# Residual add of the attention output moved to DVE, mask tiles doubled, and a new order of work

**Profiler page.** How to read it: one execution, slowest core, us unless ns; L and a number is a source line. 1 busy time by engine, 2 the same in 40 slices (tenths; PEclk the granted TensorE clock), 3 DMA queues, 4 the chain that set the end, 5 groups by cost and what they waited for, 6 DMA issues and landing times. The chain is left out here.

```text
span 1631.4 us, 29997 instructions
## 1 busy us (share of the span) xinstructions
PE 1299.2 (80%) x9486; PEld 889.7 (55%) x9486; DVE 1074.0 (66%) x3044; ACT 979.0 (60%) x1878; POOL 722.7 (44%) x886
## 2 busy tenths in 40 slices
PE   5952375688888898888888888888888898878865
PEld 4742353455666566655665666556665565545533
DVE  4744433457777777786778677867776677676754
ACT  1311221356777677776777677767776767676774
POOL 2313424236444644464446544554445444444331
PEclk9985586789999999999999899989998999998996
DMA  8762345444444444454444444444444443333200
GB/s 273 223 230 61 117 143 170 140 125 126 140 141 133 154 135 138 138 157 138 138 138 151 144 138 138 144 135 138 135 125 128 128 134 119 99 99 113 67 8 13
DMA packets 169173, 216.83 MB, mean 133 GB/s; under 512 B 19002, under 2 KB 157628, under 8 KB 162492
## 3 DMA queue, kind: packets, MB, share of 16 engines
q1 hardware_dynamic: 162876, 198.15, 39.1%
q0 software_dynamic: 6144, 16.79, 3.0%
HBM read 133.33 MB, written 79.43 MB: 130 GB/s over the span
## 5 line engine op out<-in xcount | busy, mean ns | idle before, releaser
L1110 DVE TENSOR_REDUCE mx<-mx_pair 128x4 f32<-128x1024 f32 x256 | 312.5, 1221 | 79.4 <-PE mx_pair L1370 55.2
L692 POOL TENSOR_TENSOR hid<-hid,t 128x256 f32<-128x256 f32 x256 | 195.0, 771 | 251.8 <-DVE t L1156 251.1
L848 ACT ACTIVATE pt<-ex_pair 128x1024 f32<-128x1024 f32 x256 | 261.6, 1022 | 11.5 <-PE ex_pair L1315 11.5
L1370 PE MATMUL mx_pair<-ks,qs 62*128 62x256 f32 x1024 | 144.8, 361 | 85.4 <-DVE mx L1110 61.8
L1370 PEld LDWEIGHTS mx_pair<-ks,qs 62*128 62x128 f32 x1024 | 93.1, 213 | 170.8 <-DVE mx L1110 121.5
L905 DVE BATCH_NORM_STATS2 bn<-x 128x6 f32<-128x256 f32 x192 | 72.0, 417 | 165.5 <-POOL x L696 139.9
L1331 PE MATMUL bank<-pt,va 128*32 128x256 f32 x2048 | 178.7, 423 | 0.0
L877 ACT ACTIVATE hid<-bank 128x256 f32<-128x256 f32 x256 | 98.9, 386 | 127.9 <-PE bank L1341 117.8
L1315 PE MATMUL ex_pair<-qs,ks 64*128 64x256 f32 x1024 | 138.7, 352 | 40.4 <-ACT pt L848 33.9
L1315 PEld LDWEIGHTS ex_pair<-qs,ks 64*128 64x128 f32 x1024 | 83.7, 202 | 116.4 <-issue 52.2
L1156 DVE SCALAR_TENSOR_TENSOR t<-th,bank 128x256 f32<-128x256 f32 x256 | 106.7, 417 | 44.7 <-ACT th L883 36.6
(11 more groups left out here) (213 smaller groups left out, 2805.8 us busy)
## 6 DMA issues: line engine op xcount, KB each, us to landing
ks<-ksplit_d SPq DMA_DIRECT2D x192, 128.0 KB
qs<-qsplit_d SPq DMA_DIRECT2D x192, 128.0 KB, 3.1
ys_d<-ys SPq DMA_DIRECT2D x56, 256.0 KB
xs<-xs_d SPq DMA_DIRECT2D x24, 512.0 KB
x<-in_x SPq DMA_DIRECT2D x32, 256.0 KB, 3.9
va<-in_ctxT SPq DMA_DIRECT2D x32, 256.0 KB, 3.6
xl<-in_x SPq DMA_DIRECT2D x32, 256.0 KB
x_d<-xl SPq DMA_DIRECT2D x32, 256.0 KB, 5.5
```

What stands on the lines that cost most here:

```text
L692: pool.tensor_tensor(part_, part_, t1[:, c % 2], ALU.mult).then_inc(hid_made, 1)
L848: act.activation(pt[:, slot:slot + 2].rearrange("p i a c -> p (i a c)"), ex_pair[:, :], ACT.Exp).then_inc(ex_made[u % 2], 1)
L1110: dve.tensor_reduce(mx[:, t].rearrange("p (r g j) -> p r g j", r=2, j=2)[:, :, g], mx_pair[:, :].rearrange("p (r j s) -> p r j s", r=2, j= ...
L1370: ins = pe.matmul(shared_bank(job, r)[:, j * S:(j + 1) * S], qs[par][rows, 2 * g + j, t * P:(t + 1) * P], ks[par][rows, 2 * g + j, :], sta ...
```

**Timings so far.**

| | before |
|---|---|
| median of 3 runs, us | 1632.08 (1622.58 to 1641.44) |
| the profiled execution, us | 1633.12 |
| its span, us | 1631.4 |
| busy PE, share of the span | 80% |
| busy DVE | 66% |
| busy ACT | 60% |
| busy POOL | 44% |
| DMA over the span | 133 GB/s |

**Reference program.**

```python
x = x + _L0_xattn_ref(_layernorm(x), ctx, ctx, ...)     # 12 shifts, picked by a correlation over all batches
x = x + _L0_ffn_ref(_layernorm(x), ...)                 # top-1 of 8 experts
x = x + _L1_xattn_ref(_layernorm(x), ctx, ctx, mask, ...)
x = x + _L1_ffn_ref(_layernorm(x), ...)                 # ternary weights, 127-level activations, 1024 inner
...
# inside _L1_xattn_ref, 16 heads of 16
scores = jnp.where(m == 0, jnp.float32(NEG), scores)    # m: one int32 row of 256 keys for each sequence
p_attn = jax.nn.softmax(scores, axis=-1)
x = jnp.einsum('bhqk,bhkd->bhqd', p_attn, v)
return x.transpose(0, 2, 1, 3).reshape(B, S, H * D_K) @ Wo.T + bo
```

**Change tried.** Three edits in the work, and new tables.

- `o`: DVE adds `x3` to the projection straight out of PSUM and writes `x4`. The copy on ACT and the add on POOL are gone, and the semaphore `o_out` between them.
- Mask: `mk`, `m01` and `mbias` have two buffers each. Each waits on the sequence two back, not one back. The load of the mask is a job of its own (`load_m`), no longer tied to that of the context (`load_c`).
- The numbers of `AT`, `LATER`, `LEAD` and `CHUNKS`, and so the order of work of every engine.

```diff
-    "gather": BACK + 259, "combine": BACK + 295, "load_c": BACK - 194, "mask": BACK + 263, "k": BACK + 302,
+    "gather": BACK + 265, "combine": BACK + 295, "load_c": BACK - 208, "load_m": BACK + 82, "mask": BACK + 295,
...
-        "k_write": -114, "store": -8, "k_read": -36, "load_x": -47, "load_c": 422, "q_read": -194, "q_write": 180,
-        "max_row": -145, "y_store": -11, "x2_back": -4, "stash": -87, "xs_load": 36,
+        "k_write": -127, "store": -2, "k_read": -22, "load_x": -73, "load_c": 336, "q_read": -238, "q_write": 167,
+        "max_row": -103, "y_store": -27, "x2_back": -11, "stash": -97, "xs_load": 19, "load_m": 61,
...
-        "o": 4, "scatter": -4, "gather": 66, "store": -2, "mask": -1,
+        "o": 4, "scatter": -3, "gather": 56, "store": -2, "mask": -19,
...
-LEAD = {"all": 470, "front": (691, 163), "tiles": (271, 57)}
+LEAD = {"all": 431, "front": (834, 164), "tiles": (278, 51)}
...
-        mk = over("mk", 15872, [P, S], I32)
-        m01 = over("m01", 16128, [P, S])
+        mk = over("mk", 15872, [P, 2, S], I32)
...
-                    after(sp, mb_made, b.ago(1))
-                    sp.dma_start(mk[:], bass.AP(mask.tensor, b.n * S, [[0, P], [1, S]])).then_inc(m_ld, 16)
+                if job == "load_m":
+                    after(sp, mb_made, b.ago(2))
+                    sp.dma_start(mk[:, b.par], bass.AP(mask.tensor, b.n * S, [[0, P], [1, S]])).then_inc(m_ld[b.par], 16)
...
-                if job == "o":
-                    after(pool, o_out, b)
-                    after(pool, bo_added, b)
-                    pool.tensor_tensor(x4[:, b.par], x4[:, b.par], x3[:, b.quad], ALU.add).then_inc(x4_made, 1)
                 if job == "mask":
-                    pool.wait_ge(m_ld, b.n * 16 + 16)
-                    after(pool, kf_made, b.ago(1))
-                    pool.tensor_scalar(m01[:], mk[:], 0, 0.5, ALU.is_equal, ALU.is_lt).then_inc(m01_made, 1)
+                    landed(pool, m_ld, b, 16)
+                    after(pool, kf_made, b.ago(2))
+                    pool.tensor_scalar(m01[:, b.par], mk[:, b.par], 0, 0.5, ALU.is_equal, ALU.is_lt).then_inc(m01_made, 1)
                     after(pool, m01_made, b)
-                    landed(pool, ks_ld, b.ago(1), 128)
-                    pool.tensor_scalar(mbias, mk[96:98], 0, nbig[96:98, 0:1], ALU.is_equal, ALU.mult).then_inc(mb_made, 1)
+                    landed(pool, ks_ld, b.ago(2), 128)
+                    pool.tensor_scalar(mbias[:, b.par], mk[96:98, b.par], 0, nbig[96:98, 0:1], ALU.is_equal, ALU.mult).then_inc(mb_made, 1)
...
-                if job == "o":
-                    after(act, op_ready, b)
-                    landed(act, out_st, b.ago(2), 16)
-                    act.activation(x4[:, b.par], halves(shared), ACT.Copy).then_inc(o_out, 1)
...
+                if job == "o":
+                    after(dve, op_ready, b)
+                    after(dve, bo_added, b)
+                    landed(dve, out_st, b.ago(2), 16)
+                    dve.tensor_tensor(x4[:, b.par], halves(shared), x3[:, b.quad], ALU.add).then_inc(x4_made, 1)
...
-                    use(BANKS[job][0], o_out, b.n + 1)
+                    use(BANKS[job][0], x4_made, b.n + 1)
```

More of the change, by code:

```diff
@@ L45 @@
 AT = {
-    "load_x": 40, "x2": 196, "stash": 237, "ln_a": 213, "xn_a": 119, "xT_a": 229, "route": 239, "gate": 298,
-    "sort": 315, "scatter": 283, "xs_load": 662, "tile_T": 687, "expert": 688, "y_store": 798, "x2_back": BACK + 227,
-    "gather": BACK + 259, "combine": BACK + 295, "load_c": BACK - 194, "mask": BACK + 263, "k": BACK + 302,
[L49 to L54, removed]
+    "load_x": 29, "x2": 193, "stash": 230, "ln_a": 219, "xn_a": 135, "xT_a": 231, "route": 242, "gate": 303,
+    "sort": 311, "scatter": 283, "xs_load": 659, "tile_T": 688, "expert": 691, "y_store": 790, "x2_back": BACK + 268,
+    "gather": BACK + 265, "combine": BACK + 295, "load_c": BACK - 208, "load_m": BACK + 82, "mask": BACK + 295,
+    "k": BACK + 292, "k_split": BACK + 285, "k_write": BACK + 422, "ln_b": BACK + 298, "xn_b": BACK + 317,
+    "xT_b": BACK + 372, "k_read": BACK + 331, "q": BACK + 376, "q_split": BACK + 435, "v": BACK + 384,
+    "q_write": BACK + 213, "q_read": BACK + 621, "max": BACK + 395, "max_T": BACK + 435, "max_row": BACK + 588,
+    "exp": BACK + 478, "pv": BACK + 493, "out": BACK + 519, "norm": BACK + 617, "norm_T": BACK + 622,
+    "o": BACK + 651, "ln_c": BACK + 648, "absmax": BACK + 650, "quant": BACK + 647, "quant_T": BACK + 673,
+    "gate_up": BACK + 669, "h_max": BACK + 722, "h_quant": BACK + 699, "h_T": BACK + 727, "down": BACK + 732,
+    "store": BACK + 871,
 }
@@ L58 @@
     "sp": {
-        "k_write": -114, "store": -8, "k_read": -36, "load_x": -47, "load_c": 422, "q_read": -194, "q_write": 180,
-        "max_row": -145, "y_store": -11, "x2_back": -4, "stash": -87, "xs_load": 36,
+        "k_write": -127, "store": -2, "k_read": -22, "load_x": -73, "load_c": 336, "q_read": -238, "q_write": 167,
+        "max_row": -103, "y_store": -27, "x2_back": -11, "stash": -97, "xs_load": 19, "load_m": 61,
     },
     "pool": {
-        "x2": -68, "q": 210, "xn_b": 41, "xn_a": 20, "absmax": 18, "q_split": -48, "k_split": 39, "gate_up": 40,
@@ L64 @@
-        "o": 4, "scatter": -4, "gather": 66, "store": -2, "mask": -1,
+        "x2": -72, "q": 220, "xn_b": 39, "xn_a": 16, "absmax": 16, "q_split": -47, "k_split": 20, "gate_up": 33,
+        "o": 4, "scatter": -3, "gather": 56, "store": -2, "mask": -19,
     },
     "act": {
-        "exp": 12, "k": -32, "xn_b": 3, "xT_b": -33, "max_T": 28, "gate_up": -6, "h_quant": 9, "out": -8,
-        "quant_T": -16, "q": -38, "h_T": 5, "norm_T": -5, "xn_a": 15, "xT_a": -18, "quant": 10, "absmax": -16,
-        "o": -25, "down": 6, "tile_T": 9, "route": -1,
+        "exp": 14, "k": -19, "xn_b": 5, "xT_b": -32, "max_T": 30, "gate_up": -4, "h_quant": 14, "out": -5,
@@ L70 @@
+        "quant_T": -14, "q": -23, "h_T": 10, "norm_T": -2, "xn_a": -16, "xT_a": -20, "quant": -2, "absmax": -13,
+        "o": -25, "down": 6, "tile_T": 9,
     },
     "dve": {
-        "k": -36, "norm": -12, "ln_a": -116, "quant": 8, "k_split": 1, "ln_c": -10, "ln_b": 7, "max_T": 33, "v": -7,
-        "down": 11, "h_quant": 10, "absmax": -7, "xT_a": 5, "h_max": -8, "gate_up": -4, "max": 4, "tile_T": 11,
-        "mask": -80, "gate": -58, "expert": 39, "sort": -73, "route": -6, "combine": 16,
+        "o": -24, "k": -25, "norm": -15, "ln_a": -116, "quant": 2, "k_split": 1, "ln_c": -15, "ln_b": 14,
@@ L75 @@
+        "max_T": 30, "v": -6, "down": 9, "h_quant": 17, "absmax": -10, "xT_a": 5, "h_max": -14, "gate_up": -5,
+        "max": 3, "tile_T": 11, "mask": -80, "gate": -61, "expert": 32, "sort": -68, "combine": 16,
     },
     "pe": {
-        "xT_a": -14, "o": -19, "v": -7, "k": -31, "norm": -3, "q": -32, "norm_T": -1, "max": 5, "gate_up": -4,
-        "h_T": 10, "max_T": 33, "xT_b": -28, "quant_T": -7, "down": 15, "exp": 14, "expert": 18, "tile_T": 13,
-        "pv": 10, "route": -2, "sort": -65,
+        "xT_a": -17, "o": -22, "v": -5, "k": -28, "norm": -2, "q": -23, "norm_T": -2, "max": 5, "gate_up": -4,
@@ L80 @@
+        "h_T": 9, "max_T": 32, "xT_b": -26, "quant_T": -10, "down": 14, "exp": 14, "expert": 15, "tile_T": 14,
+        "pv": 10, "route": -7, "sort": -61,
     },
 }
-LEAD = {"all": 470, "front": (691, 163), "tiles": (271, 57)}
+LEAD = {"all": 431, "front": (834, 164), "tiles": (278, 51)}
 FRONT_JOBS = "load_x", "x2", "stash", "ln_a", "xn_a", "xT_a", "route", "gate", "sort", "scatter"
@@ L88 @@
 CHUNKS = {
-    "scatter": (8, 5), "tile_T": (2, 50), "expert": (2, 59), "y_store": (2, 28), "gather": (2, 10), "max": (8, 8),
-    "exp": (8, 12), "pv": (8, 13), "out": (4, 30), "norm": (2, 1), "gate_up": (8, 8), "h_max": (2, 19),
-    "h_quant": (2, 30), "h_T": (2, 28), "down": (2, 27),
+    "scatter": (8, 3), "tile_T": (2, 53), "expert": (2, 64), "y_store": (2, 29), "gather": (2, 5), "max": (8, 8),
+    "exp": (8, 12), "pv": (8, 13), "out": (4, 31), "norm": (2, 1), "gate_up": (8, 8), "h_max": (2, 20),
+    "h_quant": (2, 30), "h_T": (2, 23), "down": (2, 28),
 }
@@ L278, in build @@
         ot = sb("ot", [P, 4, S])
+        m01 = sb("m01", [P, 2, S])
         on = sb("on", [P, T, D])
@@ L290, in build @@
         nml = narrow[P // 2:P // 2 + H]
-        mbias = narrow[3 * P // 4:3 * P // 4 + 2]
+        bias_rows = sb("bias_rows", [P, 2, S], F32R)
+        mbias = bias_rows[3 * P // 4:3 * P // 4 + 2]
         mx = sb("mx", [P, T, H])
@@ L375, in build @@
         consts = sem("consts")
-        o_out = sem("o_out")
         early_ld, raw_ld, w_ld = sem("early_ld"), sem("raw_ld"), sem("w_ld")
@@ L387, in build @@
         stacks_ready = sem("stacks_ready")
-        x_ld, c_ld, m_ld = sems("x_ld", 2), sems("c_ld", 2), sem("m_ld")
+        x_ld, c_ld, m_ld = sems("x_ld", 2), sems("c_ld", 2), sems("m_ld", 2)
         k_wr, q_wr, ks_ld = sems("k_wr", 2), sems("q_wr", 2), sems("ks_ld", 2)
@@ L570, in work @@
```

(4 more changed lines are left out.)

**Effect.** Faster: a run takes 4.9% less time than it did.

The kernel after takes 1555.86 us, median of 4 runs (1550.31 to 1561.46); before, beside it, 1632.89 us. The ratio is 0.9513 with a 95% interval of 0.9475 to 0.9551: 4.9% faster.

A forecast was written before the change was run, and what follows sets the result against it. The prediction took the steady part as bound by PE with gaps, at about 39.4 us a sequence. It gave PE 1.5 us a sequence, 31 times 1.5 is 46 us, so 1632 less 46 is 1586 us, range 1548 to 1630 us.

The forecast's parts named there:

- the gaps of PE come from fixed lists that hold each other up: Steady part: PE, busy 171.91 of 200 us, stands idle some 5.5 us a sequence because engines' fixed lists delay each other.
- DVE's stand behind POOL's add: DVE waits for POOL's residual add 22 times, 103.1 us in all, 4.7 us each; the change was to end this.
- PE gets back 1.5 us a sequence of its waits: Steady part: PE recovers 1.5 us a sequence of its waits, 46 us over 31 sequences.
- a little under half of 3.4 us: Share of PE's 3.4 us a sequence of waits taken as won, since PE had other limits between: 1.5 us.
- the prediction took both to shrink: PE's waits for maxima and exponentials, 35.6, 27.1 and 22.8 us of 1000, about 3.4 us a sequence, were the source of gain.
- DVE gains about 4 us a sequence: DVE no longer stands for POOL's add but does one add of some 0.7 us itself, gaining about 4 us a sequence.
- the clock was already at 0.95 and gave nothing: PE's clock in the steady part was read as already 0.95; the sum held no gain from it.
- the forecast of 1586 us: Predicted time of the whole kernel after the change: 1632 us less 46 us.
- the new order costs at worst 1 us a sequence more than is won, 1663 us: Strongest opposite case: the new order makes DVE and PE wait, net loss 1 us a sequence; slower by over 1%: chance 0.09.
- the wait that the prediction feared: DVE's add waits for PE's projection, with PE's next maxima behind that wait; net loss 1 us a sequence, 1663 us.
- the early mask is worth having beside the add on DVE: An earlier load and second buffer end POOL's 3.30 us mask wait; counted within the one gain of 1.5 us a sequence.

**Why the prediction was right in direction and short in size.**

**The main cause.** The time came from the chain mask load, POOL, residual add, DVE's next norm. Before, POOL waited for the mask 75.0 us from 400 to 1400 us, and the residual add stood behind that wait in its list, so DVE stood 103.1 us for the add. Cutting the chain at either link was enough: with the add moved to DVE and nothing else changed the kernel took 1577.2 us (0.9611), with the mask loaded early into two buffers and nothing else 1575.5 us (0.9612), with both 1571.1 us (0.9594). The whole change took 1555.9 us (0.9513). Moving the add takes work off ACT and POOL too, but the gain doesn't need that: the early mask leaves this work where it was and gains as much. The edits of the work alone, under the old order, give 4.1 of the 4.9%.

**That the gaps of PE come from fixed lists that hold each other up, and that DVE's stand behind POOL's add is the one that the change ends.** Right, and shown by those runs. With the add on DVE, POOL went on waiting for the mask (77.9 us) and the gain came all the same.

**That PE gets back 1.5 us a sequence of its waits.** PE's waits summed from 400 to 1400 us are 122.2 us in 25.4 sequences before and 94.4 us in 27.3 after: 4.81 less 3.46 is 1.35 us. The size was close, partly by luck, as the prediction took a little under half of 3.4 us by judgement, and the make-up was not as predicted: the waits for the exponentials fell from 0.90 to 0.15 us a sequence, those for the maxima (2.47 and 2.37 us) hardly at all, while the prediction took both to shrink. The step before it, that DVE gains about 4 us a sequence, is right for the wait itself, 103.1 us in 25.4 sequences; but DVE then waits more in other places, and its time not busy fell by 3.0 us, from 10.5 to 7.5 us a sequence.

**That the clock was already at 0.95 and gave nothing.** This is the step that failed, and the term that the sum lacked. It was read from one stretch of 200 us, the one with the highest clock and the least busy PE; the mean of the five from 400 to 1400 us is 0.934 before and 0.968 after. PE's busy time fell from 34.54 to 33.22 us a sequence for the same matmuls, 1.32 us; times the clock both are the same work (34.54 times 0.934 is 32.3, 33.22 times 0.968 is 32.2). So the 2.69 us of a sequence are 1.37 us less of PE not busy and 1.32 us less of PE busy, where the prediction had 1.5 us in all. The edits of the work bring most of both without the new order: PE is busy 33.71 us and idle 4.17 us a sequence with the add on DVE alone, 33.62 and 4.00 us with the early mask alone, and the clock is 0.964 and 0.958. Thirty-one steps of the missing 1.2 us are 37 us; the forecast of 1586 us was 30 us above the measured 1556 us. The clock falls behind quiet stretches of PE, and those of the kernel before hang on the same chain. One sequence of it (start, duration, engine, line):

```profile
927.44 1.10 POOL L700 TENSOR_SCALAR m<-mk 128x256 f32<-128x256 int32 x1 [3.69 <-DMA mk<-in_mask]
...
930.82 1.27 POOL L696 TENSOR_TENSOR x<-x 128x512 f32<-128x512 f32 x1
...
932.13 0.75 DVE L905 BATCH_NORM_STATS2 bn<-x 128x6 f32<-128x256 f32 x2 [5.53 <-POOL x L696]
...
934.46 1.09 ACT L799 ACTIVATE on<-x,nm,rs 128x256 f32<-128x256 f32 x2 [4.37 <-POOL nm L661]
...
935.72 1.01 ACT L848 ACTIVATE pt<-ex_pair 128x1024 f32<-128x1024 f32 x1
...
936.78 0.50 PE L1315 MATMUL ex_pair<-qs,ks 64*128 64x256 f32 x4 [1.45 <-ACT pt L848]
...
938.03 0.64 PE L1331 MATMUL bank<-pt,va 128*32 128x256 f32 x8
...
942.74 1.08 PE L1331 MATMUL bank<-pt,va 128*32 128x256 f32 x8
```

Busy time by stretch around it (us, then PE, weight loads, DVE, ACT, POOL, clock, DMA):

```profile
930.00:935.00 5.00, 5.00 (x36) 3.69 (x34) 1.86 (x8) 0.63 (x3) 2.92 (x5) 1.00 0.50 146
935.00:940.00 5.00, 2.24 (x22) 1.01 (x20) 3.93 (x10) 5.00 (x10) 0.00 (x0) 0.96 0.13 26
940.00:945.00 5.00, 4.68 (x27) 2.58 (x28) 2.89 (x6) 2.83 (x6) 2.70 (x3) 0.50 0.49 148
945.00:950.00 5.00, 4.70 (x43) 2.61 (x41) 4.12 (x6) 3.29 (x8) 3.38 (x5) 0.85 0.63 219
```

POOL's late add holds DVE's norm, the norm holds ACT, and ACT's exponentials (`pt`) come late for PE. PE is busy 2.24 of 5 us, and in the next stretch the clock is 0.50, the lower level of 1.2 GHz, so that eight matmuls of one kind, on `pt`, take 1.08 us where they took 0.64 us before the fall. From 400 to 1400 us PE waits for the exponentials 19 times before, and in 14 of them the clock is at its lower level within 10 us after the wait; in the kernel after 5 such waits are left, each with such a fall. Of the 200 stretches of 5 us in that time, 24 have a clock under 0.7 before and 9 after; with the add on DVE alone it is 15, with the early mask alone 14. The Trainium skill, TensorE: Matmul & The Clock Gate, section What's actually happening, says that the default is the throttled state and activity releases it; these rows agree.

**That the new order costs at worst 1 us a sequence more than is won, 1663 us.** The danger was real but lay elsewhere. With the new order on the old work the kernel took 1659.6 us (1.012), and with the whole change but the add left on ACT and POOL 1659.1 us (1.015), because POOL then stands 3.7 us a time for ACT's copy with the mask and two norms behind it, and PE waits 61.9 and 65.5 us of 1000 for the exponentials, not 22.8. With the add on DVE, the wait that the prediction feared is small: DVE waits only 12.2 us of 1000 for the projection. On top of the two edits the new order brings the last step, from 0.9594 to 0.9513. The intervals lie just apart (the upper end is 0.9551, the lower end 0.9555), and which of its moves does it was not tried.

**That the early mask is worth having beside the add on DVE.** The prediction counted both as one gain, which is right: the two don't add up, 3.9% each and 4.1% together; under the new order the mask can be loaded late again at no cost (1552.0 us), so with the add on DVE the second buffer brings nothing that these runs could measure.

**What to carry to other kernels.**

Look at what stands behind a wait in an engine's list, not only at how long the wait is: 3.1 us of waiting on the least busy engine of this kernel (POOL, 44%) cost 4% while a residual add stood behind it and nearly nothing once the add was gone. Two fixes of one chain don't add up, so price them together. A schedule is tuned to the dependencies it was derived with: the same tables were worth about 0.8% with the add on DVE and the early mask in place, and cost 1.2% without them. And where PE has gaps, read its granted clock over the whole steady part and count its fall as a term of its own.

**What the runs showed of the hardware that was not expected.**

The clock doesn't follow the idle time alone. The kernel after with the add put back on POOL leaves PE not busy 6.29 us a sequence at a mean clock of 0.968; the kernel before leaves 4.84 us and has 0.934. So it matters where the gaps lie. With the add back on POOL, ten of the fifteen waits of PE of 3.27 or 3.28 us for the exponentials are followed by ten us at full clock; in the kernel before, waits of 0.4 to 2.2 us at the same place are followed by a fall in 14 of 19 cases. There a second wait of about 1.3 us, for the maxima, comes some 3.5 us after the first, but it stands in cases without a fall too. What decides between a fall and none stays open.

Half of the gain here, 1.32 us of 2.69 a sequence, is the clock and not shorter waits as such. The new order alone shows that the two can go apart: it raised the clock to 0.960 and made the kernel slower.
